# Splitting all halves but the last of a mixture of experts, with the down products five halves behind

## The edit

Halves 0 to 3 are split as well. Their `h_hi`, `h_lo`, `dn_hi` and `dn_lo` are new work on ACT and DVE. The down product runs five halves behind, the parting of h three halves behind its product; the parts of the down weights stand in a ring of five. On DVE the low part of the weights now comes ahead of the low part of h. POOL makes the scaled input from expert 2 on, DVE that of expert 1 also; in the prologue three fill matmuls go, and the adapter and layer-norm steps of the two token tiles are reordered.

```diff
-    NP, NH, NW = 3, 5, 5
-    LAG = 3
-    WARM, FILL = 16, 3
-
-    SPLIT = [4, 5, 6, 7, 8, 9, 10, 11, 12, 13, 14, 15, 16]
+    NP, NH, NW = 3, 7, 5
+    LAG, LATER = 5, 3
+    ND = 5
+    WARM = 16
+
+    SPLIT = [0, 1, 2, 3, 4, 5, 6, 7, 8, 9, 10, 11, 12, 13, 14, 15, 16]
-    NS = 3
+    NS = 5
...
@@ gpsimd
-            for e in (1, 2):
...
-            for g in range(G - 4):
+            for g in range(G - 3):
                 e, half = divmod(g, HALVES)
                 pool.wait_ge(s_silu, g + 1)
                 pool.wait_ge(s_up, g + 1)
...
+                if g == 0:
+                    scale_input(2)
+                elif half == 1 and e + 3 < EX:
+                    scale_input(e + 3)
+                elif half == 0:
+                    input_low(e + 1)
...
@@ scalar
+            input_high(1)
             silu_of(0)
-            input_high(1)
             silu_of(1)
-            input_high(2)
             weight_high(2, 0)
             weight_high(2, 1)
+            input_high(2)
             for g in range(2, G):
                 if g == G - 1:
-                    h_high(g - 1)
+                    for late in range(g - LATER, g):
+                        h_high(late)
                 silu_of(g)
-                if split_half(g - 1) is not None and g < G - 1:
-                    h_high(g - 1)
+                if g >= LATER and g < G - 1:
+                    h_high(g - LATER)
                 e, half = divmod(g, HALVES)
-                if half == 1 and e + 1 in SPLIT_DOWN:
-                    down_high(e + 1)
-                if half == 0 and e + 2 < EX:
+                if g == 2:
+                    down_high(0)
+                if half == 0 and e in SPLIT_DOWN:
+                    down_high(e)
+                if half == 1 and e + 2 < EX:
                     input_high(e + 2)
...
@@ vector
             normalise(0)
+            normalise(1)
             centre(0)
-            normalise(1)
...
+            for e in (0, 1):
+                nc.vector.tensor_tensor(by_batch(xs[:, e, :]), by_batch(x2T[:, :]), each_token(coef[:, e, :]),
+                                        ALU.mult).then_inc(s_xs, 1)
...
             for g in range(2, G - 1):
                 product_of(g)
-                if split_half(g - 1) is not None:
-                    h_low(g - 1)
                 e, half = divmod(g, HALVES)
-                if half == 0 and e in SPLIT_DOWN:
-                    down_low(e)
                 if e + 2 < EX:
                     weight_low(e + 2, half)
-            h_low(G - 2)
+                if g == 2:
+                    down_low(0)
+                if g >= LATER:
+                    h_low(g - LATER)
+                if half == (0 if e == EX - 1 else 1) and e in SPLIT_DOWN:
+                    down_low(e)
+            for g in range(G - 1 - LATER, G - 1):
+                h_low(g)
...
@@ tensor
             token_major(0)
+            pe.wait_ge(s_w2, 16)
+            adapted(0, (0, 1))
             token_major(1)
-            pe.wait_ge(s_w2, 16)
-            adapted(0)
+            adapted(0, (2,))
+            adapted(1, (0, 1, 2))
...
             gamma_of(0)
-            adapted(1)
             gamma_of(1)
             plus_beta(0)
             plus_beta(1)
             plus_norm(0)
-            busy(FILL)
             plus_norm(1)
```

More of the change, by code:

```diff
@@ L105, in adapter_moe @@
         h = sb("h", [P, NH, CHUNK])
-        dn_hi = sb("dn_hi", [P, len(SPLIT_DOWN), F], F32R)
-        dn_lo = sb("dn_lo", [P, len(SPLIT_DOWN), F], F32R)
+        dn_hi = sb("dn_hi", [P, ND, F], F32R)
+        dn_lo = sb("dn_lo", [P, ND, F], F32R)
         h_hi = sb("h_hi", [P, NS, CHUNK], F32R)
@@ L245, in _, with scale_input, input_low @@
             pool.wait_ge(s_x2T, TT)
-            for e in (1, 2):
+            def scale_input(e):
                 nc.gpsimd.tensor_tensor(by_batch(xs[:, e, :]), by_batch(x2T[:, :]), each_token(coef[:, e, :]),
                                         ALU.mult).then_inc(s_xs_pool, 1)
-            for g in range(G - 4):
+            def input_low(e):
+                pool.wait_ge(s_xshi, e)
+                nc.gpsimd.tensor_tensor(xs_lo[:, e, :], xs[:, e, :], xs_hi[:, e, :].bitcast(F32),
+                                        ALU.subtract).then_inc(s_xslo_pool, 1)
+            for g in range(G - 3):
                 e, half = divmod(g, HALVES)
@@ L285, in input_high @@
             def input_high(e):
-                act.wait_ge(s_xs_pool, e)
+                if e == 1:
+                    act.wait_ge(s_xs, 2)
+                else:
+                    act.wait_ge(s_xs_pool, e - 1)
                 nc.scalar.activation(xs_hi[:, e, :], xs[:, e, :], ACT.Copy).then_inc(s_xshi, 1)
@@ L291, in down_high @@
                 cols = split_cols(e)
-                nc.scalar.activation(dn_hi[:, SPLIT_DOWN.index(e), cols], dn_raw[:, e, cols], ACT.Copy).then_inc(s_dhi, 1)
+                if e - ND in SPLIT_DOWN:
+                    act.wait_ge(s_down, HALVES * (e - ND + 1))
+                nc.scalar.activation(dn_hi[:, e % ND, cols], dn_raw[:, e, cols], ACT.Copy).then_inc(s_dhi, 1)
             def h_high(g):
@@ L406, in down_low @@
                 dve.wait_ge(s_dhi, n + 1)
-                nc.vector.tensor_tensor(dn_lo[:, n, cols], dn_raw[:, e, cols], dn_hi[:, n, cols].bitcast(F32),
+                nc.vector.tensor_tensor(dn_lo[:, e % ND, cols], dn_raw[:, e, cols], dn_hi[:, e % ND, cols].bitcast(F32),
                                         ALU.subtract).then_inc(s_dlo, 1)
@@ L417, in _ @@
             dve.wait_ge(s_x2T, TT)
-            nc.vector.tensor_tensor(by_batch(xs[:, 0, :]), by_batch(x2T[:, :]), each_token(coef[:, 0, :]), ALU.mult).then_inc(s_xs, 1)
+            for e in (0, 1):
+                nc.vector.tensor_tensor(by_batch(xs[:, e, :]), by_batch(x2T[:, :]), each_token(coef[:, e, :]),
+                                        ALU.mult).then_inc(s_xs, 1)
             dve.wait_ge(s_x2hi, 1)
@@ L479, in token_major, with adapted @@
                 nc.tensor.matmul(y_ps[t][:, 0:D], x_in[:, tok(t)], ident[:, :], start=True, stop=False)
-            def adapted(t):
-                for i in range(KA):
+            def adapted(t, units):
+                for i in units:
                     if i == 1:
@@ L490, in adapted @@
                     mm = nc.tensor.matmul(y_ps[t][:, 0:D], hid[:, i, tok(t)], w2_in[:, i, :], start=False, stop=i == KA - 1)
-                mm.then_inc(s_y, 1)
+                if i == KA - 1:
+                    mm.then_inc(s_y, 1)
             def gamma_of(t):
@@ L565, in down_of @@
                         cols = slice(k * N, (k + 1) * N)
-                        mm = three(down_ps[:, 0:N], dn_hi[:, place, d], dn_lo[:, place, d],
-                                   h_hi[:, n % NS, cols], h_lo[:, n % NS, cols], first=False, last=False)
+                        mm = three(down_ps[:, 0:N], dn_hi[:, e % ND, d], dn_lo[:, e % ND, d],
+                                   h_hi[:, n % NS, cols], h_lo[:, n % NS, cols], first=g == 0 and k == 0, last=False)
                     mm.then_inc(s_down, 1)
```

## What the kernel has to compute

```python
g = jnp.einsum('bsd,edf->ebsf', h, Wg)
u = jnp.einsum('bsd,edf->ebsf', h, Wu)
expert_outs = jnp.einsum('ebsf,efd->ebsd', jax.nn.silu(g) * u, Wd)
expert_output = jnp.einsum('be,ebsd->bsd', gating_probs, expert_outs)
shared = jnp.einsum('bsf,fd->bsd', jax.nn.silu(h @ Sg) * (h @ Su), Sd)
sg = shared_gate_prob[:, :, None]
return (1.0 - sg) * expert_output + sg * shared
```

## The kernel as it stood

| what | value |
|---|---|
| time, median of 3 runs | 56.71 us (56.61 to 56.78) |
| time of the profiled execution | 56.29 us |
| span of the profiled execution (slowest core) | 54.5 us |
| PE busy | 50.2 us (92%) |
| DVE busy | 40.9 us (75%) |
| ACT busy | 35.2 us (65%) |
| POOL busy | 15.1 us (28%) |
| first split gate matmul starts | 15.13 us |
| last down product starts, ends | 50.81 us, 51.84 us |
| PE, DVE busy in the window 34 to 38 us | 4.00 us, 4.00 us of 4 |
| PE, DVE busy in the window 46 to 50 us | 4.00 us, 2.86 us of 4 |
| granted clock of PE in all stretches from 10.9 us on | 1.00 |

### One profiled run, no edit

How to read it: one execution, slowest core, us unless ns; L and a number is a source line. 1 busy time by engine, 2 the same in 40 slices (tenths; PEclk the granted TensorE clock), 3 DMA queues, 4 the chain that set the end, 5 groups by cost and what they waited for, 6 DMA issues and landing times.

```text
span 54.5 us, 1350 instructions; the slowest of 8 cores (53.5 to 54.5 us)
## 1 busy us (share of the span) xinstructions
PE 50.2 (92%) x374; PEld 46.7 (86%) x374; DVE 40.9 (75%) x79; ACT 35.2 (65%) x71; POOL 15.1 (28%) x28
## 2 busy tenths in 40 slices
PE   1996999999999999999999999999999999999900
PEld 1663789779889999999999999999999999999700
DVE  0202664828999999998999999999999988578030
ACT  0064062239999958499799899999989564680000
POOL 3820001608595635052240414424015000000000
DMA  0299999999989999999810000000000000000002
GB/s 0 33 250 270 229 289 302 329 286 313 305 292 365 322 355 274 305 387 341 319 54 14 0 0 6 0 0 0 0 0 0 12 0 0 0 0 6 0 0 96
DMA packets 3051, 7.84 MB, mean 144 GB/s; under 512 B 346, under 2 KB 612, under 8 KB 3044
## 3 DMA queue, kind: packets, MB, share of 16 engines
q1 hardware_dynamic: 3024, 7.74, 45.4%
q10 hardware_dynamic: 20, 0.01, 0.1%
HBM read 7.62 MB, written 0.13 MB: 142 GB/s over the span
## 4 chain that ended last, share of the span: by engine, by line
PE 86%; DMA 7%; issue 1%; DVE 1%; DVEq 0%
PE down_ps L576 8%; DMA small_in<-in_small 7%; PE up_ps L522 7%; PE gate_ps L522 7%; PE gate_ps L523 7%; PE gate_ps L524 7%; PE up_ps L524 7%; PE up_ps L523 7%; PE down_ps L524 6%; PE down_ps L522 6%; PE down_ps L523 6%; PE gate_ps L531 3%; PE up_ps L550 3%; PE gate_ps L460 3%; PE up_ps L490 2%; PE gate_ps L490 1%
## 5 line engine op out<-in xcount | busy, mean ns | idle before, releaser
L277 ACT ACTIVATE silu<-gate_ps 128x512 f32<-128x512 f32 x18 | 10.7, 596 | 4.3 <-PE gate_ps L524 4.1
L394 DVE TENSOR_TENSOR h<-up_ps,silu 128x512 f32<-128x512 f32 (+1 forms) x18 | 12.0, 669 | 1.3 <-ACT silu L277 1.2
L390 DVE TENSOR_TENSOR gu_lo<-gu_raw,gu_hi 128x512 fp32r<-128x512 f32 x16 | 11.7, 739 | 0.2
L522 PE MATMUL gate_ps<-x2T_hi,gu_hi 128*128 128x256 f32 x32 | 9.9, 311 | 0.0
L283 ACT ACTIVATE gu_hi<-gu_raw 128x512 fp32r<-128x512 f32 x16 | 9.8, 622 | 0.0
L413 DVE TENSOR_TENSOR h_lo<-h,h_hi 128x512 fp32r<-128x512 f32 x13 | 9.1, 699 | 0.3 <-issue 0.3
L523 PE MATMUL gate_ps<-x2T_hi,gu_lo 128*128 128x256 f32 x32 | 9.0, 280 | 0.0
L524 PE MATMUL gate_ps<-x2T_lo,gu_hi 128*128 128x256 f32 x32 | 8.9, 278 | 0.0
L522 PE MATMUL up_ps<-xs_hi,gu_hi 128*128 128x256 f32 x31 | 8.8, 283 | 0.0
L258 POOL TENSOR_TENSOR xs_lo<-xs,xs_hi 128x256 fp32r<-128x256 f32 x7 | 5.8, 835 | 10.5 <-ACT silu L277 10.5
L524 PE MATMUL up_ps<-xs_lo,gu_hi 128*128 128x256 f32 x31 | 8.7, 281 | 0.0
(11 more groups left out here) (95 smaller groups left out, 87.7 us busy)
## 6 DMA issues: line engine op xcount, KB each, us to landing
gu_raw<-in_gate_up SPq DMA_DIRECT2D x9, 512.0 KB, 11.0
dn_raw<-in_down SPq DMA_DIRECT2D x9, 256.0 KB, 14.4
small_in<-in_small SPq DMA_DIRECT2D x1, 329.5 KB, 3.9
w_in<-in_w SPq DMA_DIRECT2D x1, 192.0 KB, 4.0
outT<-result SPq DMA_DIRECT2D x1, 128.0 KB, 1.7
tables_in<-in_tables ACTq DMA_DIRECT2D x1, 10.0 KB
```

Of the source, the lines that this page charges most:

```text
L277: nc.scalar.activation(silu[:, g % NP, :], gate_ps[g % NP][:, :], ACT.Silu).then_inc(s_silu, 1)
L390: nc.vector.tensor_tensor(gu_lo[:, e % NW, m, :], gu_raw[:, e, m, :], gu_hi[:, e % NW, m, :].bitcast(F32), ALU.subtract).then_inc(s_wlo, 1)
L394: nc.vector.tensor_tensor(h[:, g % NH, cols], up_bank(g, k)[:, cols], silu[:, g % NP, cols], ALU.mult).then_inc(s_h, 1)
L522: nc.tensor.matmul(ps, a_hi, b_hi, start=first, stop=False)
```

## Expected

PE was taken to bound the kernel before, DVE after. DVE's last `h_lo` near 50.35 us, then PE's 0.72 and 1.03 us, gave 52.1 against 51.84 us, 0.25 later: 56.95 us, 8 in 10 between 56.1 and 57.6.

## Measured

Change in run time: +8.0%.

| | before | after |
|---|---|---|
| time, median | 56.62 us | 61.09 us |
| lowest to highest of 6 runs each | 56.28 to 56.78 us | 60.98 to 61.21 us |
| ratio, 95% interval | | 1.0798 (1.0758 to 1.0838) |
| time of the profiled execution | 56.29 us | 61.07 us |
| span of its slowest core | 54.5 us | 59.5 us |

The change makes the kernel 8% slower.

A forecast was written before the change was run, and what follows sets the result against it.

The forecast's parts named there:

- The bound moves from PE to DVE: Whole kernel: PE bounds it before, until its last down product at 51.84 us; the change shifts the bound to DVE.
- DVE gets six more operations at 0.60 us, 3.6 us in all: On DVE: four more `h_lo` and two more `dn_lo`, 0.60 us each from start to start, 3.6 us in all.
- DVE reaches half 2 1.1 us earlier: DVE before the product of half 2 (18.74 us): shorter prologue and fewer GpSimd operations start it 1.1 us earlier.
- Of DVE's time about 1.0 us went beside GpSimd operations and stays: DVE from half 2 to the last `h_lo`: of 2.7 us not spent on operations, about 1.0 stays beside GpSimd operations.
- The 1.7 us of DVE's idle time can be filled: Same DVE stretch: 1.7 us was idle and can take added operations, so the stretch grows by 1.9 us.
- the wait for a high part: On DVE: waits for high parts may add some tenths, as `gu_lo` now follows the product directly.
- The forecast end of the last low part of h: On DVE: the last `h_lo` ends near 50.35 us, against 49.54 us before.
- Behind the last low part of h PE has one split and one unsplit product, about 1.75 us: End of PE: a split product of 0.72 us and the unsplit one of 1.03 us with its drain, ending at 52.1 us.
- PE's gain is lost in waits: On PE: the 0.95 us gain goes in waits, early for the first split down product's `h_lo`, late for the last.
- The clock stays: PE's clock throughout the kernel: the prediction does not mention it and gives no size or chance.
- The strongest way to the other side: DVE starts half 2 so early that its list hides; PE stays the bound, gains 0.95 us: 55.75 us; no separate chance.

## Review

### Why the prediction was wrong

It forecast 56.95 us, 8 times in 10 between 56.1 and 57.6 us; measured were 61.09 us.

**The main cause.** At the full clock of PE the changed kernel is bound by DVE, and DVE loses 3.5 us in seven operations that run beside GpSimd's (1.14 to 1.22 us each instead of 0.68). With PE fed zeros in the up and down products, which kept the clock at full on all cores, the changed kernel took 59.68 us, and 56.53 us when GpSimd's work of the expert stage was cut to one column: 3.15 us. It takes two things together. With the added splits taken back, the stretches remain (five, 2.4 us) and the cores at the full clock (a mean of 0.99 or more) have a span of 54.65 us, as DVE's idle time takes them up; with the added splits and no stretches, 54.45 us; with both, 57.4 to 57.8 us, against 54.15 to 54.3 us before the change. The stretches came from a shift of phase: before, each `xs_lo` of GpSimd (the low part of the scaled input) from 18.8 us on started within 0.32 us of the start of a product `h` on DVE, which reads PSUM; after, 0.47 to 0.82 us behind it, when DVE turned to operations with both inputs in SBUF; with the delay of the down product alone raised from three halves to five, six of DVE's operations with both inputs in SBUF were stretched to 1.06 to 1.23 us and the full-clock cores lost 0.9 us. The Trainium skill, "SBUF — State Buffer", section "Who interferes with whom", says that a VectorE instruction with two SBUF inputs contends with a GpSimd instruction that reads SBUF, and that issue order decides which of the two blocks. The traces agree: `h` was never stretched (mean 663 ns after, 669 before), and a `gu_lo` (the low part of the gate and up weights, with both inputs in SBUF) that began 0.13 us after `xs_lo` took 1.17 us and ended 0.56 us after it.

**The second cause.** In the comparison that gave the 8%, most cores of the changed kernel (49 of 64 core spans) had a low mean clock of PE, in the profiled execution 0.81 from 18 to 19.5 us on, and the kernel before showed 1.00 on all cores of its profile; its six times, 56.28 to 56.78 us, also lie far below the 60.3 us or more that it takes elsewhere when a core's clock falls early. At 0.81 a split matmul takes 0.133 us instead of 0.117, and PE is the bound again: after its first wait, 1.47 us for the first low part of h, it hardly stood still. DVE was as full there, but PE ended 3.5 us behind its last low part of h, against 2.2 us at the full clock. GpSimd's work costs these cores through that first wait: cut to one column it left them 1.2 us shorter (58.1 against 59.3 us on one chip). As 59.68 us is the changed kernel at the full clock, about 3.1 of the 4.5 us lost need no lower clock, and the clock adds the remaining 1.4 us; this is an estimate, as the two numbers come from different comparisons. Why the clock fell for the changed kernel there and not for the one before is not settled. On another chip the changed kernel without the added splits had it on 30 of 48 core spans, the kernel before on 18 of 56, and the kernel before with the longer delay alone on 10 of 48, so neither the splits nor the delay alone explain it. The new prologue alone did not make it more frequent on a chip where it was frequent already (60 of 80 against 76 of 104), a pause of PE at 18 us did not prevent it, and with zeros it did not fall at all. On a chip where the kernel before has the low clock too, the change costs 0.7 us in time, 62.05 against 61.33 us.

Point by point:

- *The bound moves from PE to DVE.* Right at the full clock: DVE had 0.41 us of idle time from half 2 to the last low part of h. On cores at the low clock DVE was as full, but PE sets the end.
- *DVE gets six more operations at 0.60 us, 3.6 us in all.* Right: undisturbed ones still start 0.60 us apart. By themselves they cost nearly nothing, as they fit into idle time and an earlier start: 54.45 us at the full clock with them and without GpSimd's work.
- *DVE reaches half 2 1.1 us earlier.* About right: over the eight cores it was 1.25 us on average, 16.94 against 18.19 us.
- *Of DVE's time about 1.0 us went beside GpSimd operations and stays.* **This is the step that failed.** It carried the sum of the old trace over to a kernel whose DVE order and PE delay had both been changed; in the new order it was 3.5 us on both full-clock cores of the profile. From half 2 to the last low part of h DVE was forecast to take 32.7 us, 1.9 more than before; it took 35.7 us, and 32.2 us with GpSimd's work cut. The forecast end of the last low part of h, 50.35 us, became 52.27 and 53.58 us on these two cores.
- *The 1.7 us of DVE's idle time can be filled.* Nearly: 0.41 us stayed idle, the wait for a high part that the prediction had named.
- *Behind the last low part of h PE has one split and one unsplit product, about 1.75 us.* Too little: it took 2.2 us, as PE was still in the down product of half 15 when that low part was done, and had those of halves 16 and 17 to do.
- *PE's gain is lost in waits.* Right in kind at the start: PE waited 1.5 to 1.7 us for the first low part of h, and 0.7 us at the full clock when GpSimd's work was cut. At the end PE did not wait for the last low part: it was behind.
- *The clock stays.* This was assumed without a word, from 1.00 in all rows of the old trace. It fell, and in the profiled execution it made the slowest cores. By the estimate above this is 1.4 us of the miss, and even without it 59.68 us lies above the forecast range.
- *The strongest way to the other side, 55.75 us with PE as the bound and a hidden DVE list.* It did not show: with GpSimd's work cut to one column, full-clock cores took 54.45 us, no less than the 54.3 us before the change on the same chip. Two fills that this kernel makes in its prologue may hide some tenths.

### What to carry to other kernels

Where two engines get in each other's way, the cost in the old trace belongs to the old phase: before a change of order or delay, look which operation of the one starts while the other runs, and price the worst meeting, here 0.5 us each, for every pair that can meet. An engine with 0.4 us of idle time left in 36 has no room for that; free it of what can stall it before giving it more work. And compare kernels at equal granted clock, core by core: on the chip where both kernels showed both clocks this change costs 3.5 us of span at the full clock (57.8 against 54.3 us) and 0.2 us at the lower one (59.3 against 59.1 us).

### What the runs showed of the hardware

- The granted clock fell to 0.81 mostly by pairs of cores: in the profiled execution of the changed kernel cores 0 to 5 fell between 18 and 19.5 us, cores 6 and 7 stayed at 1.00. On one chip the kernel before had a low clock on 18 of 56 core spans, on another on 76 of 104, and in the profile of the comparison that gave the 8% on none.
- With zeros in up and down products, PE's instructions and their sizes unchanged, the full clock (0.99 or more) stayed on all 64 core spans. The Trainium skill, "TensorE: Matmul & The Clock Gate", section "Seeing it yourself", says that the limiter depends on the data and that zeros do not trip it, which agrees.
- At 0.81 six split matmuls of 256 columns took 0.80 us against 0.69 to 0.72 us at the full clock, 1.11 to 1.16 times as long and not 1.23 times (1/0.81).
- A raw float32 product of 256 columns, described as two passes, shows as two matmul records, and costs 0.43 us (in the trace before, 0.98 us from the start of an unsplit down product to the second gate matmul behind it, less one step of 0.12, for the two products of a half), against 0.36 us for the three split matmuls that replace it.
- Without any GpSimd operation of size, the low parts of h kept to 687 ns on average over 17; a single `xs_lo` of 0.74 us that starts just ahead of a DVE operation with both inputs in SBUF adds 0.5 us to it.
